# Joined score units in attention, and the low part of h on three engines for nine tiles

**Profiler page.** How to read it: one execution, slowest core, us unless ns; L and a number is a source line. 1 busy time by engine, 2 the same in 40 slices (tenths; PEclk the granted TensorE clock), 3 DMA queues, 4 the chain that set the end, 5 groups by cost and what they waited for, 6 DMA issues and landing times.

```text
span 208.7 us, 3987 instructions; the slowest of 8 cores (207.7 to 208.7 us)
## 1 busy us (share of the span) xinstructions
PE 191.1 (92%) x1260; PEld 136.0 (65%) x1260; DVE 167.4 (80%) x440; ACT 124.9 (60%) x237; POOL 113.4 (54%) x120
## 2 busy tenths in 40 slices
PE   7968979998898999779999999999999999999894
PEld 2424558775785888567534444434688888889793
DVE  3899999999999999985584122756899999999971
ACT  3145887499332365485689979997566544563430
POOL 5369862777745025753454446687518475455520
PEclk9999999999999999999999999999999999999999
DMA  5990000000000003995161999500000000000021
GB/s 130 216 258 13 3 0 0 2 0 3 0 0 3 0 3 69 160 148 78 20 137 21 178 157 161 89 3 0 5 0 0 2 3 25 25 0 0 28 77 50
DMA packets 6335, 10.79 MB, mean 52 GB/s; under 512 B 1068, under 2 KB 4524, under 8 KB 6316
## 3 DMA queue, kind: packets, MB, share of 16 engines
q1 hardware_dynamic: 6316, 10.56, 26.6%
HBM read 3.21 MB, written 1.05 MB: 20 GB/s over the span
## 4 chain that ended last, share of the span: by engine, by line
DVE 34%; PE 28%; issue 16%; DMA 6%; POOL 6%; ACT 6%; SPq 3%; DVEq 0%; POOLq 0%; ACTq 0%
PE psum L871 5%; DVE h L986 5%; DMA area<-in_L_ffn_w_up 4%; DVE h_max L992 4%; PE psum L857 4%; DVE h_code L1017 4%; ACT area L721 4%; DVE h_y L1009 3%; PE psum L801 3%; PE psum L803 3%; PE psum L802 3%; DVE hT_lo L1023 2%; PE psum L886 2%; DMA slots<-qT 2%; DVE xT_lo L979 2%
## 5 line engine op out<-in xcount | busy, mean ns | idle before, releaser
L721 ACT ACTIVATE area<-psum 128x1024 f32<-128x1024 f32 (+3 forms) x64 | 41.0, 709 | 8.0 <-PE psum L857 7.5
L801 PE MATMUL psum<-gu_hi,xT_hi 128*128 128x480 f32 (+1 forms) x96 | 37.5, 390 | 1.6 <-issue 0.8
L686 ACT ACTIVATE silu<-psum,gate_scale 128x240 f32<-128x240 f32 (+1 forms) x48 | 21.6, 454 | 24.6 <-PE psum L803 22.4
L802 PE MATMUL psum<-gu_lo,xT_hi 128*128 128x480 f32 (+1 forms) x96 | 36.1, 376 | 0.0
L803 PE MATMUL psum<-gu_hi,xT_lo 128*128 128x480 f32 (+1 forms) x96 | 36.0, 375 | 0.0
L600 POOL TENSOR_TENSOR h_n<-h,h_rs 128x704 f32<-128x704 f32 x16 | 22.2, 1390 | 22.3 <-DVE h_rs L1004 22.3
L613 POOL TENSOR_SCALAR_AFFINE_SELECT area<-area 128x512 f32<-128x512 f32 x32 | 20.3, 635 | 21.8 <-ACT area L721 21.4
L606 POOL TENSOR_TENSOR h_q<-h_code,h_den 128x704 f32<-128x704 bf16 x16 | 22.2, 1386 | 18.0 <-DVE h_code L1017 17.1
L834 PE MATMUL psum<-dn_hi,hT_hi 128*128 128x256 f32 x96 | 27.9, 292 | 0.9 <-DVE hT_hi L1025 0.4
L835 PE MATMUL psum<-dn_lo,hT_hi 128*128 128x256 f32 x96 | 26.8, 281 | 0.0
L886 PE MATMUL psum<-idle_work 128*128 128x512 bf16 x92 | 24.5, 399 | 1.5 <-DVE idle_work L1092 1.5
(11 more groups left out here) (104 smaller groups left out, 369.2 us busy)
## 6 DMA issues: line engine op xcount, KB each, us to landing
slots<-qT SPq DMA_DIRECT2D x48, 128.0 KB, 4.9
out<-x SPq DMA_DIRECT2D x8, 128.0 KB, 1.8
area<-in_L_ffn_w_down SPq DMA_DIRECT2D x2, 352.0 KB, 9.7
x<-in_L_attn_x SPq DMA_DIRECT2D x2, 256.0 KB, 5.3
x<-in_L_attn_x SPq DMA_DIRECT2D x1, 512.0 KB, 10.1
area<-in_L_ffn_w_gate SPq DMA_DIRECT2D x2, 240.0 KB, 6.2
area<-in_L_ffn_w_up SPq DMA_DIRECT2D x2, 240.0 KB, 7.4
area<-in_L_ffn_w_gate SPq DMA_DIRECT2D x1, 224.0 KB, 9.4
```

Source lines behind the costliest of these rows:

```text
L721: act.activation(prob[kt][:, 2 * hp:2 * hp + 2, :], two_banks("score", n)[:, :, 0:S - kt * P], ACT.Exp, scale=float(HD) ** -0.5).then_inc( ...
L801: pe.matmul(both, hi[:, k, :], gu_hi[:, k, w], start=(k == 0), stop=False)
L802: pe.matmul(both, hi[:, k, :], gu_lo[:, k, w], start=False, stop=False)
```

**Timings so far.**

| what | value |
|---|---|
| median of 3 runs (lowest to highest) | 210.61 us (210.1 to 210.99) |
| profiled execution, its own time | 210.13 us |
| its span (the cores: 207.7 to 208.7) | 208.7 us |
| busy TensorE / VectorE / ScalarE / GpSimd | 191.1 / 167.4 / 124.9 / 113.4 us |
| exponentials, L721, 64 | 41.0 us, 709 ns each |
| matmul of 480 columns, L801 | 390 ns |
| filler matmuls, L886, 92 | 24.5 us |
| chain of waits by engine | VectorE 34%, TensorE 28%, issue 16% |

**Task.**

```python
def fp4_quant_dequant(x):
    xb = x.reshape(shape[:-1] + (shape[-1] // BLOCK, BLOCK))
    scale = jnp.max(jnp.abs(xb), axis=-1, keepdims=True) / 6.0
    scale = jnp.maximum(scale, jnp.float32(1e-12))
    xn = xb / scale
    idx = jnp.searchsorted(_MID, jnp.abs(xn))
    q = _GRID[idx] * jnp.sign(xn) * scale
...
    gate = fp4_linear(x, w_gate)          # 256 -> 704
    y = fp4_linear(x, w_up)
    h = jax.nn.silu(gate) * y
    return fp4_linear(h, w_down)          # 704 -> 256
...
    q = k = v = qkv                       # 16 heads of 16, causal softmax
    w = jnp.einsum('bhqd,bhkd->bhqk', q, k) / jnp.sqrt(jnp.asarray(hd, x.dtype))
...
    x = x + 0.5 * _L0_ffn_ref(_layernorm(x, axis=-1), ...)
    x = x + _L0_attn_ref(_layernorm(x, axis=-1))
    x = x + 0.5 * _L0_ffn_ref(_layernorm(x, axis=-1), ...)
```

**Modification.** The scores of key tiles 2 and 3 (256 and 128 query columns) of a pair of heads go side by side into the same two banks and have one exponential of 2 x 384 elements; a group then has 6 score units in place of 8. VECTOR_LOW names seven tiles whose low part VectorE makes as before. For the other nine, TensorE adds minus the high part to the turned tile in PSUM (h_sub, two matmuls) and ScalarE copies the low part out (h_lo of ScalarE). The four orders, the bank orders and the lengths of the fillers are written anew; there are 100 filler matmuls in place of 92.

```diff
-VECTOR_LOW = (0, 1, 2, 3, 4, 5, 6, 7, 8, 9, 10, 11, 12, 13, 14, 15)
+VECTOR_LOW = (5, 6, 7, 12, 13, 14, 15)
...
-    50, 3, 11, 3, 1, 2, 2, 1, 1, 3, 1, 2, 2, 3, 3, 1, 1, 1, 1
+    63, 3, 2, 2, 1, 3, 7, 2, 3, 6, 5, 3
...
+    SCORED = ((0,), (1,), (2, 3))
+    NS = 2 * len(SCORED)
+
+    def score_unit(n):
+        G, k = divmod(n, NS)
+        return G, SCORED[k // 2], k % 2
...
-        PROB = [GH * (S - kt * P) for kt in range(TPS)]
+        PROB = [GH * sum(S - kt * P for kt in tiles) for tiles in SCORED]
...
-        prob = [carve(n).rearrange("p (h n) -> p h n", h=GH) for n in PROB]
+        scored = [carve(n).rearrange("p (h n) -> p h n", h=GH) for n in PROB]
+        prob = scored[0:2] + [scored[2][:, :, 0:2 * P], scored[2][:, :, 2 * P:3 * P]]
...
-                pool.wait_ge(at["probs"], 2 * unit + 2)
+                G, kt = divmod(unit, TPS)
+                pool.wait_ge(at["probs"], NS * G + 2 * min(kt, 2) + 2)
...
-                at_least(act, at["pv"], unit - TPS + 1)
-                act.activation(prob[kt][:, 2 * hp:2 * hp + 2, :], two_banks("score", n)[:, :, 0:S - kt * P], ACT.Exp,
+                at_least(act, at["pv"], TPS * (G - 1) + tiles[-1] + 1)
+                to = scored[min(tiles[0], 2)][:, 2 * hp:2 * hp + 2, :]
+                act.activation(to, two_banks("score", n)[:, :, 0:to.shape[2]], ACT.Exp,
...
+                first = 0
+                for kt in tiles:
+                    cols = slice(first, first + S - kt * P)
+                    first = cols.stop
+                    for hh in range(2):
+                        rows = slice(64 * hh, 64 * hh + 3 * HD)
+                        mm = pe.matmul(two_banks("score", n)[:, hh, cols],
+                                       keyT[rows, G % SIDES, hp, kt * P:(kt + 1) * P],
+                                       queryT[rows, G % SIDES, hp, kt * P:S], start=True, stop=True)
```

The parts of the orders of before (-) and after (+) in which the first block's tiles meet, on TensorE:

```diff
-    down:1 turn_h:2 warm:10 turn_h:3 down:2 down:3 warm:11 turn_x:2 warm:12 turn_x:3 warm:13 gate_up:12
-    gate_up:13 gate_up:14 gate_up:15 gate_up:16 gate_up:17 gate_up:18 gate_up:19 turn_q:0 turn_q:1
...
+    w_turn:9 w_sub:7 gate_up:9 w_sub:8 w_sub:9 turn_h:0 gate_up:10 h_sub:0 gate_up:11 turn_x:2 down:0
+    gate_up:12 gate_up:13 turn_h:1 gate_up:14 h_sub:1 gate_up:15 down:1 turn_x:3 turn_h:2 gate_up:16 h_sub:2
+    turn_h:3 gate_up:17 down:2 h_sub:3 gate_up:18 down:3 gate_up:19 gate_up:20 turn_h:4 gate_up:21 h_sub:4
```

More of the change, by code:

```diff
@@ L45 @@
[L45 to L49, removed]
@@ new lines @@
+    pv:13 turn_o:1 score:24 score:25 pv:14 turn_o:2 score:26 pv:15 score:27 turn_o:3 score:28 score:29 pv:16
+    score:30 score:31 score:32 pv:17 pv:18 pv:19 score:33 score:34 score:35 pv:20 score:36 pv:21 score:37
+    turn_o:4 score:38 pv:22 pv:23 score:39 score:40 score:41 pv:24 score:42 pv:25 score:43 score:44 pv:26
+    score:45 score:46 pv:27 pv:28 score:47 pv:29 turn_o:5 pv:30 turn_o:6 pv:31 turn_x:4 warm:11 turn_o:7
+    turn_x:5 gate_up:24 gate_up:25 gate_up:26 gate_up:27 gate_up:28 gate_up:29 gate_up:30 gate_up:31
@@ new lines @@
+    w_grid_y:5 rstd:1 w_grid_y:6 w_grid_code:5 x_den:1 w_grid_code:6 x_lo:0 x_rc:1 ln_stats:2 w_grid_y:7
+    x_grid_y:1 w_grid_code:7 x_grid_code:1 x_top:2 x_top:3 w_den:7 ln_var:2 w_rs:7 h_mul:0 h_mul:1 h_mul:2
+    h_top:0 x_lo:1 h_den:0 h_mul:3 h_rs:0 h_mul:4 w_grid_y:8 w_grid_y:9 w_grid_code:8 w_grid_code:9
+    h_grid_y:0 h_grid_y:1 h_grid_code:0 h_grid_code:1 rstd:2 x_den:2 x_den:3 x_rc:2 h_mul:5 h_mul:6 h_mul:7
+    h_top:1 h_mul:8 h_den:1 x_grid_y:2 h_rs:1 x_grid_code:2 h_top:2 x_rc:3 h_mul:9 h_mul:10 h_grid_y:2
@@ new lines @@
+    h_den:2 h_grid_code:2 h_rs:2 h_mul:11 h_grid_y:3 x_grid_y:3 x_lo:2 add_y:0 h_grid_code:3 h_grid_y:4
+    h_grid_y:5 h_grid_code:4 h_grid_code:5 h_top:3 h_mul:12 h_den:3 h_mul:13 h_rs:3 x_grid_code:3 h_mul:14
+    h_top:4 h_grid_y:6 h_den:4 h_grid_code:6 h_rs:4 h_grid_y:7 h_mul:15 h_grid_code:7 add_y:1 x_lo:3
+    h_grid_y:8 h_grid_code:8 h_grid_y:9 h_mul:16 h_grid_code:9 h_mul:17 h_top:5 h_den:5 add_y:2 h_rs:5
+    h_mul:18 h_grid_y:10 h_grid_y:11 add_y:3 h_grid_code:10 attn_stats:0 h_mul:19 attn_var:0 h_mul:20
@@ new lines @@
+    h_grid_code:11 h_top:6 attn_rstd:0 h_mul:21 ln_apply:0 h_den:6 values:0 h_rs:6 add_y:4 h_mul:22 q_lo:0
+    q_lo:1 h_grid_y:12 h_grid_y:13 h_grid_code:12 h_lo:5 h_grid_code:13 h_mul:23 h_top:7 h_den:7 h_rs:7
+    add_y:5 h_lo:6 h_grid_y:14 h_grid_y:15 h_grid_code:14 h_grid_code:15 add_y:6 h_lo:7 add_y:7 attn_stats:1
+    attn_var:1 o_copy:0 attn_rstd:1 ln_apply:1 rsum:0 values:1 q_lo:2 context:0 q_lo:3 o_copy:1 o_copy:2
+    rsum:1 context:1 rsum:2 context:2 o_copy:3 rsum:3 context:3 ln_stats:3 ln_var:3 o_copy:4 rstd:3 x_top:4
@@ new lines @@
+    x_den:4 x_rc:4 rsum:4 context:4 o_copy:5 x_top:5 x_den:5 x_rc:5 x_grid_y:4 x_grid_code:4 o_copy:6
+    x_grid_y:5 rsum:5 x_grid_code:5 context:5 rsum:6 o_copy:7 context:6 x_lo:4 rsum:7 context:7 x_lo:5
+    ln_stats:4 ln_var:4 h_mul:24 h_mul:25 x_top:6 h_mul:26 rstd:4 h_top:8 x_top:7 h_den:8 h_mul:27 h_mul:28
+    x_den:6 h_mul:29 h_rs:8 h_top:9 x_den:7 x_rc:6 x_rc:7 h_den:9 h_mul:30 h_mul:31 h_grid_y:16 h_grid_y:17
+    h_grid_code:16 h_grid_code:17 x_grid_y:6 x_grid_y:7 x_grid_code:6 h_mul:32 x_grid_code:7 h_top:10 h_rs:9
@@ new lines @@
+    h_den:10 h_rs:10 x_lo:6 h_mul:33 h_mul:34 x_lo:7 h_mul:35 h_grid_y:18 h_grid_y:19 h_mul:36 h_grid_y:20
+    h_grid_y:21 h_grid_code:18 h_grid_code:19 h_grid_code:20 h_mul:37 h_grid_code:21 h_top:11 h_mul:38
+    h_den:11 h_rs:11 h_top:12 h_den:12 h_rs:12 h_mul:39 h_mul:40 h_grid_y:22 h_grid_y:23 h_grid_code:22
+    h_mul:41 h_mul:42 h_mul:43 h_top:13 add_y:8 h_grid_y:24 h_grid_code:23 h_grid_code:24 h_grid_y:25
+    h_mul:44 h_grid_code:25 h_den:13 h_top:14 h_rs:13 h_den:14 h_rs:14 h_mul:45 h_mul:46 h_grid_y:26
@@ new lines @@
+    w_lo:8 w_lo:9 h_hi:0 gate:9 gate:10 h_mags:2 h_lo:0 gate:11 h_mags:3 x_mags:3 x_hi:2 h_mags:4 h_mags:5
+    gate:12 gate:13 h_hi:1 gate:14 h_lo:1 h_mags:6 gate:15 h_mags:7 x_hi:3 h_mags:8 h_hi:2 h_mags:9 gate:16
+    h_lo:2 h_hi:3 gate:17 h_lo:3 gate:18 h_mags:10 h_mags:11 gate:19 gate:20 h_hi:4 gate:21 h_lo:4 gate:22
+    q_hi:0 q_hi:1 h_mags:12 h_mags:13 h_hi:5 gate:23 h_hi:6 h_mags:14 h_mags:15 exps:0 exps:1 exps:2 exps:3
+    h_hi:7 exps:4 exps:5 exps:6 exps:7 exps:8 exps:9 exps:10 exps:11 exps:12 exps:13 q_hi:2 q_hi:3 exps:14
@@ new lines @@
+    exps:15 exps:16 exps:17 exps:18 exps:19 exps:20 exps:21 exps:22 exps:23 exps:24 exps:25 exps:26 exps:27
+    exps:28 exps:29 exps:30 exps:31 exps:32 center:8 center:9 exps:33 exps:34 exps:35 exps:36 exps:37
+    exps:38 center:10 center:11 exps:39 exps:40 exps:41 exps:42 exps:43 exps:44 exps:45 x_mags:4 exps:46
+    exps:47 x_mags:5 x_hi:4 x_hi:5 gate:24 gate:25 center:12 center:13 gate:26 center:14 center:15 gate:27
+    gate:28 gate:29 gate:30 gate:31 h_mags:16 h_mags:17 gate:32 x_mags:6 x_mags:7 gate:33 gate:34 gate:35
@@ new lines @@
+    x_quant:1 w_norm:7 ln_pow:2 h_norm:0 w_quant:7 h_quant:0 x_norm:2 h_norm:1 x_quant:2 x_norm:3 h_norm:2
+    h_quant:1 h_quant:2 h_norm:3 x_quant:3 h_norm:4 h_quant:3 h_quant:4 h_norm:5 attn_pow:0 h_quant:5
+    h_norm:6 h_quant:6 h_norm:7 h_quant:7 mask:0 mask:1 mask:2 mask:3 mask:4 mask:5 attn_pow:1 mask:6 mask:7
+    mask:8 add:0 mask:9 mask:10 mask:11 mask:12 mask:13 mask:14 mask:15 add:1 add:2 mask:16 mask:17 add:3
+    mask:18 mask:19 ln_pow:3 mask:20 mask:21 x_norm:4 mask:22 mask:23 add:4 mask:24 mask:25 x_norm:5 mask:26
@@ L179 @@
-    down:11 down:14
+    warm:0 w_turn:1 w_mags:6 x_mags:1 w_mags:8 h_mags:1 w_turn:9 h_mags:2 h_mags:5 gate_up:15 gate_up:16
+    down:2 gate_up:19 down:4 h_mags:12 turn_h:6 score:1 turn_h:7 score:7 score:9 score:11 score:13 score:14
+    score:15 score:18 score:21 score:23 score:25 score:27 score:29 score:32 score:35 score:40 score:43
+    score:46 x_mags:5 turn_x:5 gate_up:30 gate_up:34 h_mags:20 gate_up:42 gate_up:44 gate_up:46 down:9
+    turn_h:13 turn_h:15
+    """,
+    """
+    w_turn:0 warm:4 warm:6 warm:8 gate_up:2 w_turn:7 gate_up:10 h_mags:3 turn_h:1 turn_h:2 down:3 turn_h:4
@@ new lines @@
+    score:39 score:42 score:45 score:47 turn_x:4 gate_up:28 gate_up:33 gate_up:37 gate_up:43 turn_h:9
+    h_mags:27 down:10 down:11 down:14
+    """,
+    """
+    w_mags:3 x_mags:0 warm:7 gate_up:0 w_mags:9 gate_up:7 turn_h:0 x_mags:3 h_mags:7 h_mags:9 h_mags:10
+    gate_up:22 h_mags:13 h_mags:15 score:2 score:4 score:6 score:8 score:10 score:12 turn_q:3 score:16
+    score:19 score:22 score:24 score:26 score:28 score:31 score:34 score:37 score:39 score:42 score:45
+    score:47 turn_o:6 gate_up:27 h_mags:17 turn_h:8 h_mags:19 gate_up:41 turn_h:9 h_mags:26 h_mags:29
@@ new lines @@
+    turn_h:12 down:13
+    """,
+    """
+    w_mags:2 w_turn:2 w_mags:7 gate_up:4 h_mags:0 w_turn:8 gate_up:11 gate_up:12 h_mags:6 h_mags:8
+    gate_up:17 h_mags:11 turn_q:1 down:5 score:0 score:2 score:4 score:6 score:8 score:10 turn_q:2 score:16
+    score:19 score:22 score:24 score:26 pv:16 pv:20 pv:24 turn_o:7 gate_up:29 x_mags:6 turn_h:8 h_mags:18
```

(24 more changed lines are left out.)

147 lines of the change are left out of this document (37 added, 110 removed).

**After the run.** Run time went down by 0.7%.

The changed kernel takes 209.55 us against 210.85 us for the kernel before (medians of runs on shared chips), a ratio of 0.993 with a 95% interval of 0.990 to 0.996: 1.3 us faster, where 4.5 us were forecast. Its profiled execution took 209.55 us, with a span of 208.1 us (the cores: 205.4 to 208.1).

A forecast was written before the change was run, and what follows sets the result against it. The prediction took VectorE as the feed-forward blocks' tightest engine, with TensorE also full in the second and limiting attention's gain. Savings of 3, 0.5 and 1 us made 4.5 us, from 210.6 to 206.0 us, range 202.0 to 210.5.

The forecast's parts named there:

- three terms of the sum: Savings forecast for the whole kernel: first feed-forward block 3 us, second feed-forward block 0.5 us, attention 1 us; 4.5 us together.
- 3 us from the first block: First feed-forward block: handing over low parts frees 5.5 us of VectorE, of which 3 us were counted as saved.
- Second block: 0.5 us counted: Second feed-forward block: 4.4 us of VectorE freed, but added matmuls on busy TensorE eat most; 0.5 us saved.
- Attention: 1 us counted: Attention: merged exponentials save 2.8 us of ScalarE, but with TensorE busy 47.08 of 50 us only 1 us reaches the end.
- The counter-case: Whole kernel: in-order queues wait for longer turns, second block pays 2.6 us of matmuls; near 212.5 us; slower given 0.14.

**Why the forecast of 206.0 us was too far.**

**The main cause of what was measured.** The change gains 0.7% because attention is shorter: from the first to the last exponential 49.02 us in place of 53.57 on cores at full clock, of which 0.6 us only moves behind the last exponential. TensorE is the fullest engine of that stretch (50.88 us busy of 53.57 before, 46.12 of 49.02 after). Of its 4.76 us, 2.2 come from the joined units, whose score matmuls follow each other more closely (18.0 to 18.3 us in all three kernels with joined units that were read for it, 20.2 us before). The products with the values cover 1.5 us less, 0.5 of it because eight more stand behind the stretch; the rest is turns and fillers that stand outside it now. The joined units alone do not shorten the stretch: put into the old orders they made it 54.78 us. So the gain needs the new orders as well, and how much the new order of attention would give without joined units was not measured. The rest of the forecast gain did not come: the first exponential starts 1.3 us later, and a fall of TensorE's clock in the gap ahead of attention takes back 0.95 us. That the kernel is faster, as forecast, was partly luck: of the three terms of the sum, the largest did not come, and the smaller one of attention came out about four times its size.

**The step that failed: 3 us from the first block.** The prediction took VectorE as the limit of that block, by its 19.80 busy us of 20, and counted 3 of the 5.5 us freed as saved. The relief is real: VectorE is 8.9 us less busy in all. But the first exponential starts at 91.75 us in place of 90.47. It waits for two things: for ScalarE, which first has to copy out the scaled values of tile 7 and load a table, and for the scores, which need the fourth tile's sum, the norm, the turned heads and their copies by DMA. In the kernel before ScalarE came last, at 90.46 us (medians over the eight cores), 3.5 us behind those DMAs. In the changed kernel ScalarE is ready at 90.95 us. VectorE's last step for tile 7 ended 0.6 us later than before: up to there VectorE worked only 2.0 us less, as the new order put other steps ahead, and waited 2.4 us more. And now the scores come last, since tiles 4 to 7 run among tiles 0 to 3: the fourth tile's sum comes 9.1 us later and the turned heads 3.2 us later.

Four kernels part the handover from the orders, by the start of the first exponential (medians over the cores; low part of tiles 0 to 4 on VectorE, or handed over):

| orders | on VectorE | handed over |
|---|---|---|
| of before | 90.47 us | 92.74 us |
| new | 94.92 us | 91.75 us |

The new orders by themselves cost 4.4 us of the first block, and the handover wins 3.2 of that back. In the old orders the same handover costs 2.3 us: up to its last step for tile 7 VectorE then worked 5.3 us less than before, and waited 9.5 us in place of 2.6, mostly for ScalarE's copies, which stood behind the low copies in ScalarE's order. A share of 99% said that VectorE was full; it did not say that the chain would shorten with it.

**Second block: 0.5 us counted, none found.** The reason given, that TensorE is full there too, holds: with the handover of tiles 8 to 11 alone VectorE was 3.09 us less busy from 146 to 190 us, TensorE 43.36 us of 44, and from the last exponential to the last sum into x it took 61.61 us, 0.3 us more than before. The two added matmuls of a tile have durations of 444 and 280 ns, 724 ns together, where at most 650 were estimated. In the changed kernel the block itself is about 0.5 us longer.

**Attention: 1 us counted, about 3.9 us found (4.5 less 0.6).** The gain was there, but it was sized by ScalarE's saving alone, with TensorE's 47.08 of 50 us as a fixed limit. Two sizes were off. ScalarE's 2.8 us from durations (608 + 386 − 818 ns, 16 times) are 1.9 us of busy time, because neighbouring exponentials overlap: before, the 64 durations add up to 45.4 us and cover 41.0. With the joined exponentials made by two instructions again, each of the 16 added instructions cost 56 ns of busy time, and the ratio to the kernel before was 0.997, not clear of the 0.993 of the whole change. And TensorE's work is not fixed: the 126 score matmuls shrank from 20.2 to 18.0 us. The Trainium skill ("ScalarE: Activation LUTs", section "What ACT_TABLE_LOAD costs") says that ACTIVATEs back to back overlap by about 93 ns. The trace agrees roughly: in the kernel before, 41 pairs of exponentials stand back to back on the slowest core, with a median overlap of 104 ns.

**Left out of the sum: the clock.** In the gap between the last tiles and the first scores, where TensorE waits 2.95 us for a DMA, its granted clock fell to 0.50 on seven of the eight cores. With 19 more fillers there, the clock stayed at 1.00 and the kernel took 208.01 us, a ratio of 0.9885 in place of 0.993. By stages, at full clock, the first exponential's start gives +1.3 us, attention −3.9 and the second block +0.5, together −2.1 us; the clock's 0.95 us bring it to −1.15, beside −1.3 us measured.

**The counter-case was partly right.** It said that the new orders would make the in-order queues wait for the longer turn, and end near 212.5 us. Where the orders were not written for it, the handover in the first block did make the queues wait and cost 1.9% (1.0% in the one execution with every core at full clock). The new orders hide most of it: up to its last step for tile 7 VectorE waits 2.4 us more than before there, and 6.9 us more in the old orders. The kernel is faster.

**Parts and orders.** None of the parts gains in the old orders: the first handover alone +1.9%, the second +0.5%, the joined units +1.1% (both engines' savings were there, and TensorE's waits ahead of scores and products grew from 2.9 to 6.1 us). Out of the new orders each handover costs when taken away, +2.1% and +2.6% (a part of the latter is a second fall of the clock); for the merged exponential, +0.4%, that is not clear of noise. So the gain belongs to parts and orders together. Which moves of the orders make it stays open: of these only the place of two down steps was tried, and it cost 0.8% moved apart in the old order and 2.9%, with a lower clock, moved together in the new one. In the mixed kernels a step was put where its operand was ready, and other places might do better.

**What to carry to other kernels.**

Look for what the next stage waits for last, before and after the change, and count relief of a full engine only as far as it brings that forward. Here it was ScalarE's work on tile 7 before, and the turned heads and their copies after. With in-order queues a part of a change can't be priced apart from the order around it: the same handover cost 1 to 1.9% in one order and was worth 2.1% in another. After any reordering look at the clock row first, since such a loss can be cheap to mend: here 19 fillers in a gap with a wait of 2.95 us gave back 0.45%. Then look again at what the next stage waits for: these fillers ended behind the copies, and the first exponential waited about 1.16 us for the scores behind them.

**What the runs showed of the hardware.**

- A matmul engine that is 93% busy over the span can still lose its clock at one spot: 2.95 us of waiting, behind some sparse work, and the granted clock fell to 0.50 on seven cores of eight; the eighth, with a wait of 2.91 us, kept 1.00.
- The same 126 score matmuls, of the same shapes, cover 20.2 us in units of two and 18.0 us when the last two key tiles' four stand together.
- An exponential taken away by merging saves less than the durations say: by splitting again 56 ns each, where the rows by shape gave 176 ns. Exponentials back to back overlap, by 104 ns in the median.
